# A gated recurrence beside a mixture of experts: two waits in another order, and fewer products of zeros at the end

**Trace summary.** One profiled execution on the slowest core, in us unless ns is written; L12 is line 12 of the kernel. 1 busy time (PEld: TensorE's weight loads), 2 busy tenths in 40 slices (PEclk: granted clock), 3 DMA queues, 4 the chain that ended last, 5 costly groups with the idle time before them and its releaser, 6 DMA issues.

```text
span 1366.1 us, 83284 instructions
## 1 busy us (share of the span) xinstructions
PE 1333.9 (98%) x35606; PEld 912.0 (67%) x35606; DVE 1015.9 (74%) x5797; ACT 808.2 (59%) x4395; POOL 8.2 (1%) x26
## 2 busy tenths in 40 slices
PE   7989999999999999999999999999999999999997
PEld 7666666667666666666666666666666666766554
DVE  4558877777777777777777777777777777777655
ACT  4136556566666666666666666666666666665554
POOL 1000000000000000000000000000000000000000
PEclk9999999999999999999999999999999999999999
DMA  8410100101111010101001010100101111010110
GB/s 259 132 26 16 31 25 20 41 10 42 19 31 25 22 40 10 43 20 31 25 22 40 10 42 19 36 23 21 38 10 42 20 42 20 25 31 10 42 20 11
DMA packets 43400, 47.56 MB, mean 35 GB/s; under 512 B 7192, under 2 KB 38424, under 8 KB 43032
## 3 DMA queue, kind: packets, MB, share of 16 engines
q1 hardware_dynamic: 43032, 42.25, 12.3%
HBM read 25.46 MB, written 16.78 MB: 31 GB/s over the span
## 4 chain that ended last, share of the span: by engine, by line
PE 92%; DVE 4%; ACT 3%; issue 1%; DMA 1%; SPq 0%
PE up_ps L958 26%; PE zc_bank L1058 22%; PE dn_ps L931 20%; PE r_bank L1058 12%; PE aux L931 4%; PE misc L931 4%; PE up_ps L931 2%; DVE t_rT L811 1%; DVE rhT L814 1%; ACT t_r L558 1%; ACT x1T L517 1%; DMA xT_all<-in_L_cond_w 1%; ACT t_h L578 1%; DVE terms L832 0%; ACT gru_raw L459 0%
## 5 line engine op out<-in xcount | busy, mean ns | idle before, releaser
L578 ACT ACTIVATE t_h<-zc_bank 128x32 f32<-128x32 f32 x1024 | 146.2, 194 | 251.8 <-PE zc_bank L1058 251.7
L558 ACT ACTIVATE t_r<-r_bank 128x32 f32<-128x32 f32 x1024 | 146.7, 195 | 220.1 <-PE r_bank L1058 208.1
L931 PE MATMUL dn_ps<-we_sb,hid_e 128*32 128x256 f32 x4096 | 269.1, 379 | 1.4 <-DVE x_all L715 1.4
L1058 PEld LDWEIGHTS r_bank<-whT,hist 128*8 128x8 f32 x8192 | 118.5, 88 | 190.0 <-DVE hist L835 185.5
L832 DVE STREAM_TRANSPOSE terms<-t_h 128x32 f32<-128x32 f32 x1024 | 156.5, 192 | 114.5 <-ACT t_h L578 107.2
L811 DVE STREAM_TRANSPOSE t_rT<-t_r 128x32 f32<-128x32 f32 x1024 | 156.1, 191 | 109.0 <-ACT t_r L558 72.5
L1058 PE MATMUL zc_bank<-whT,rhT 128*8 128x64 f32 x8192 | 212.0, 219 | 11.0 <-DVE rhT L814 8.6
L1058 PE MATMUL r_bank<-whT,hist 128*8 128x64 f32 x8192 | 211.7, 220 | 2.6 <-DVE hist L835 0.9
L1058 PE MATMUL zc_bank<-whT,hist 128*8 128x64 f32 x8192 | 209.5, 219 | 1.1 <-issue 1.1
L1058 PEld LDWEIGHTS zc_bank<-whT,rhT 128*8 128x8 f32 x8192 | 132.5, 88 | 97.9 <-ACT t_z L560 28.1
L958 PE MATMUL up_ps<-x_high,we_low 128*128 128x256 f32 x512 | 157.2, 307 | 0.7 <-issue 0.7
(11 more groups left out here) (125 smaller groups left out, 1680.9 us busy)
## 6 DMA issues: line engine op xcount, KB each, us to landing
gate_inputs_by_token<-gru_raw SPq DMA_DIRECT2D x32, 384.0 KB, 2.3
gru_raw<-gate_inputs_by_token SPq DMA_DIRECT2D x256, 48.0 KB
x_all<-in_x SPq DMA_DIRECT2D x32, 128.0 KB
out<-gru_raw SPq DMA_DIRECT2D x32, 128.0 KB
x_all<-in_L_cond_W1e SPq DMA_DIRECT2D x1, 2048.0 KB, 12.1
we_sb<-in_L_cond_W2e SPq DMA_DIRECT2D x1, 2048.0 KB, 13.2
xT_all<-in_L_cond_w SPq DMA_DIRECT2D x2, 512.0 KB, 6.1
w_sb<-in_L_cond_w SPq DMA_DIRECT2D x1, 512.0 KB, 8.0
```

Source lines behind the costliest of these rows:

```text
L558: act.activation(t_r[:, i, :], r_ps[:, i * Q:(i + 1) * Q], ACT.Tanh, scale=0.5).then_inc(tr_ready, 1)
L578: act.activation(t_h[:, i, :], c_ps[:, i * Q:(i + 1) * Q], ACT.Tanh, scale=-1.0).then_inc(th_ready, 1)
L931: done = pe.matmul(ps[Q * j:Q * (j + 1), col:col + cols], lhsT[:, Q * j:Q * (j + 1)], rhs, start=first, stop=last, tile_position=(0, Q * j ...
L1058: done = pe.matmul(ps[Q * j:Q * j + B, :], lhsT[:, k, :], whT[:, gate, k, j * GW:(j + 1) * GW], start=False, stop=(k == NI - 1), tile_posi ...
```

**Timings so far.**

- median of 3 runs: 1372.05 us (1370.12 to 1372.86)
- the profiled execution: 1367.91 us, span 1366.1 us
- mean granted TensorE clock: 0.997
- TensorE matmul busy: 1333.9 us (98%)
- VectorE busy: 1015.9 us (74%)
- ScalarE busy: 808.2 us (59%)

**Task.**

```python
def step(H, xs):
    xz, xr, xh = xs
    Z = sigmoid(xz + H @ Whz.T + bhz)
    R = sigmoid(xr + H @ Whr.T + bhr)
    H_tilda = tanh(xh + R * H @ Whh.T + bhh)
    H_new = Z * H + (1.0 - Z) * H_tilda
    Y = H_new @ Whq.T + bhq
    return (H_new, Y)
_, Ys = jax.lax.scan(step, h0, (Xz, Xr, Xh))      # x: 8 x 512 x 256, H: 8 x 256
x = x + transpose(Ys, (1, 0, 2))
```

**Modification.** In the c product, the wait for `tz_ready` stands behind the first wait for `rhT_ready`, and no longer ahead of it; both still stand ahead of the first matmul. In `fill_rest`, which has two slots in each step, a product of zeros is put only in the first slot, where before it was put in each empty one.

```diff
@@ -1038,7 +1038,7 @@
                 if 0 <= p < NPAIR:
                     for m in UP_GAP2[r]:
                         up(p, m)
-                for slot in GAP2[r]:
+                for at, slot in enumerate(GAP2[r]):
                     kind, i, d, part = slot or ("none", 0, 0, 0)
                     t = 2 * p + d
                     if kind == "down" and 0 <= t < NT:
@@ -1049,7 +1049,7 @@
                         project(t, i, part)
                     elif kind == "out" and 0 < n <= NT:
                         output(n - 1, part)
-                    elif scan and p >= NPAIR:
+                    elif scan and p >= NPAIR and at == 0:
                         keep_busy()
 
             def gate_product(ps, gate, lhsT, k):
@@ -1139,9 +1139,10 @@
                         done.then_inc(z_done, 1)
                     fill_up(p, r, scan)
                     if scan:
-                        pe.wait_ge(tz_ready, TS * n + s + 1)
                         for k in range(NI):
                             pe.wait_ge(rhT_ready, g + k + 1)
+                            if k == 0:
+                                pe.wait_ge(tz_ready, TS * n + s + 1)
                             done = gate_product(c_ps, 2, rhT, k)
                         done.then_inc(c_done, 1)
                     fill_rest(n, p, r, scan)
```

**Outcome.** Run time went down by 1.7%.

The changed kernel takes 1348.78 us (median of 4 runs, 1346.91 to 1350.36), the kernel before 1372.45 us beside it: a ratio of 0.983, 95% interval 0.981 to 0.985. The profiled execution spans 1345.8 us against 1366.1 us, at a mean granted clock of 0.998 against 0.997.

The account below looks back on a forecast made before the run. The prediction took the 512-step recurrence, a chain through four engines, as the bound, with TensorE's other work filling waits. 512 x 0.05 = 26 us off 1372 gave 1346 us; it predicted 1347 us, 8 times in 10 between 1338 and 1380.

Parts of the forecast that it names:

- The first c product's release: Start of each step's first c product, after rhT: claimed to lie on the recurrence's path in all 512 steps.
- The late wait is the separate instruction: At the c product: rhT's wait taken as an instruction ahead of the matmul, t_z's as riding on it; 0.05 us more.
- 0.05 us in each of 512 steps, 26 us: c product's load: 0.12 us after rhT against the r load's 0.07 us after its state; 0.05 us given back each step.
- the same two engines, idle before: c and r product releases compared: same engines, both idle before, 0.05 us more where two waits stand.
- The products of zeros that were taken out: Some 30 late steps, after the c product, beside tanh, transpose and scan: given no gain if the granted clock stays.
- The rival: At the c product: rhT already rides on the matmul, so the change adds 0.05 us per step, about 1398 us; slower 0.20.

**Why the forecast of 1347 us came out, and which of its steps missed.**

The change moved the kernel from 1372.45 to 1348.78 us, and the order of the two waits made the gain: with the waits swapped alone the kernel took 1350.92 us, with the products of zeros taken out alone 1370.48 us, against 1371.12 us of the kernel before beside both. Of two waits ahead of the first matmul of the c product, the one written last became a separate semaphore instruction on TensorE, 512 times, and the other rode on the matmul. Before, the separate one was the wait for rhT, which ends last; after, it is the wait for t_z, which was met 0.2 us earlier.

Point by point:

1. "The first c product's release is on the path that sets the end, in all steps." Right. Each part of the step behind it kept its length (tanh to scan 0.48 us, state to r tanh 0.53 us), so what the release gained the step gained.

2. "The late wait is the separate instruction, and the matmul must still be issued behind it." Right, and shown twice. The trace has the separate instruction on the line of the rhT wait before and on that of the t_z wait after. And an early second wait added to the r product cost 0.084 us in a late step (one of the last 44, without expert work) where it was written ahead of the wait for the state, and nothing where it was written behind it. In the kernel before, the load started 0.025 us after the separate instruction ended, and 0.114 us after rhT; with rhT on the matmul, 0.053 us after rhT. The Trainium skill, Perfetto Trace Analysis, section Per-engine timelines, has an instruction that the sequencer alone executes hold it until its semaphores are met, while a TensorE instruction is pushed into a wait queue and the sequencer goes on. The trace agrees: the separate wait for rhT, 0.051 us long, started 0.039 us after rhT, and the load came behind it.

3. "0.05 us in each of 512 steps, 26 us." The forecast took 0.05 us for the load behind a separate late wait and put it into every step. This is the term that was mis-sized, twice over, in opposite directions. In a late step the gain was 0.086 us (2.461 to 2.375 us): 0.06 us of the load, and 0.022 us more, as the first matmul started 0.03 us behind its load when the wait was separate. The forecast left this second part out, though the trace of before has it: a matmul at 1336.96 us, its load at 1336.93 us. In the steps with expert work, nine in ten, the gain was 0.028 us (2.462 to 2.434 us): the load hardly moved (0.114 to 0.112 us after rhT) and little but the second part was had. Together 467 x 0.028 + 44 x 0.086 = 16.9 us, of the 26 us forecast. That the sum still came near is luck, owed to the rest: between the profiled executions 2.1 us in single long steps and 1.3 us ahead of the first step. Between the medians of the runs the rest is 23.7 - 16.9 = 6.8 us with the whole change and 20.2 - 16.3 = 3.9 us with the swap alone; no run pins it down.

4. The step that failed: "the same two engines, idle before", read from one late step and taken for all. In a step with expert work TensorE isn't idle before the c product. Four expert matmuls stand there, and the c load starts 0.21 us after the last of them starts, in both kernels; in the changed one this distance hardly varies (0.204 to 0.209 us) while the one from rhT does (0.095 to 0.119 us). Before, this limit and the separate wait ended within some 0.01 us of each other, so that only one of them could be seen. With one of these expert matmuls left out in each step, the changed kernel took 1326.40 us (load 0.053 us after rhT, step 2.377 us), while the kernel before took 1369.96 us against 1371.12 us: free time ahead of the product was worth next to nothing as long as the separate wait held it, and 24.5 us, against the kernel with the waits swapped alone, once it didn't. The Trainium skill, TensorEngine Tiling (Array Packing), section Key Properties, says that a change of tiling mode drains TensorE. The rows fit that, though no run tests it: expert matmuls, on the whole array, follow each other at 0.12 us, and the c product, on tiles of 32 columns, starts 0.21 us after the start of the last.

5. The products of zeros that were taken out were given nothing, as long as the granted clock stays. Right: without them alone the kernel took 0.9997 of the time before (0.998 to 1.001), the granted clock 0.995 and 0.998 in the kernels without them, against 0.997.

The rival, 1398 us if rhT already rode on the matmul, failed on the first point that it needed. It had the direction of the wrong order right, but its price far too small: 0.05 us in each step, 26 us, where a wait put in the wrong order on the r product took 1446.32 us against 1351.83 us in the right one.

The forecast's chances sat badly with its sum: 0.62 went to faster, which counts here from 2%, although 1347 us in place of 1372 us is 1.8%. The measured 1.7% is the outcome that had 0.18.

**What to carry to other kernels.**

Where an instruction on the chain has two waits, look in the trace for the separate semaphore instruction and see on which line it stands; the wait that ends last has to ride on the instruction itself. Here that was a matter of writing it first, and worth 0.03 to 0.09 us in each step. Before a saving is multiplied by the number of steps, take it from each kind of step: one that is idle ahead of the wait shows the whole price, a full one may have a second limit just behind the first, and then the next gain lies in that one.

**What the runs showed that was not expected.**

- The price of a separate late wait isn't only the delay of its own load. On the r product it also brought 62.1 us of long steps, against 7.6 us, 73 of them more than 0.3 us over the median. In that trace 281 transfers of 16384 bytes on the queue for instructions stand against 72002 instructions of TensorE, one for every 256, and 65 of the 73 steps stall at one and the same place of these 256, until 1.2 to 1.7 us after such a transfer ended. The separate instruction ran 1.03 us ahead of its load where the early wait stood in it, and 0.08 us where the late one did. That the lost lead is why these transfers come too late is an inference from these numbers that no run tests alone.
- A matmul behind a separate wait started 0.03 us after its weight load; where the late wait rode on it, both started together (702.02 and 702.05 against 692.51 and 692.51). That made 0.022 us of each step, and in the steps with expert work it was nearly all that was gained.
